# A transformer layer with routed experts on eight cores: the residual kept in the output, the normalized sum added to it there by scatter-adds

## The edit

x1 is stored to `out` and `x1s` goes; all reloads of x1 go, and VectorE's last addition with them. The normalized y is added into `out` by 32 scatter-adds that GpSimd issues between its 1/sqrt steps (it takes the token numbers from the table that the routing uses), in place of 32 plain stores on ScalarE's queue. y has a place for each of the 32 chunks, over both weight buffers, with the loads held to 12 ahead of the statistics. y's zeros are issued in 16 pieces of 1 MB in the last five iterations; before, one piece of 4 MB went out in iteration 31 and three after the last one.

```diff
     def zero_y(e, q):
-            e.dma_start(ys[q * NTOK // 4:(q + 1) * NTOK // 4, :].rearrange(
-                "(p c) (a n) -> p (c a) n", c=8, a=2),
-                zero[:, :].unsqueeze(1).to_broadcast([128, 16, E // 2])).then_inc(y_zero, 16)
+            rows = NTOK // 16
+            e.dma_start(ys[q * rows:(q + 1) * rows, :].rearrange(
+                "(p c) (a n) -> p (c a) n", c=2, a=2),
+                zero[:, :].unsqueeze(1).to_broadcast([128, 4, E // 2])).then_inc(y_zero, 16)
...
     # SyncE, in iteration i
-                    e.dma_start(x1s[c * C:(c + 1) * C, :], xb[c % NX]).then_inc(x1_out[c % NX], 16)
+                    e.dma_start(out[c * C:(c + 1) * C, :], xb[c % NX]).then_inc(x1_out[c % NX], 16)
...
+                if i >= NIT - 5:
+                    for q in range((i - NIT + 5) * 16 // 5, (i - NIT + 6) * 16 // 5):
+                        zero_y(e, q)
...
     # SyncE, behind the iterations
-            for q in range(1, 4):
-                zero_y(e, q)
...
-            e.wait_ge(h_mm, KT2)
-            e.dma_start(x1x, x1v[:, 24:29, :]).then_inc(x1_in[3], 16)
-            e.wait_ge(h_mm, KT2 * (NBLK - 2))
-            e.dma_start(x1h[0], x1v[:, 0:8, :]).then_inc(x1_in[0], 16)
...
-            for c in range(NY):
-                e.dma_start(yt[c], ys[c * C:(c + 1) * C, :]).then_inc(y_in[c], 16)
-            e.dma_start(x1l, x1v[:, 29:32, :]).then_inc(x1_in[4], 16)
-            for c in range(NY, NCH):
-                e.wait_ge(o_out[c % NY], 16 * (c // NY))
-                e.dma_start(yt[c % NY], ys[c * C:(c + 1) * C, :]).then_inc(y_in[c % NY], 16)
+            for c in range(NCH):
+                if c >= NY:
+                    e.wait_ge(fmv_done, c - NY + 1)
+                e.dma_start(yt[c], ys[c * C:(c + 1) * C, :]).then_inc(y_in[c % NY], 16)
...
     # GpSimd, behind the blocks
+            def add_out(c):
+                e.wait_ge(yn_done, c + 1)
+                e.indirect_dma_start(
+                    out[:, :], bass.IndirectOffsetOnAxis(token[:, c, 0, 0:1], 0), yt[c], None,
+                    bounds_check=last_out, compute_op=ALU.add).then_inc(o_out[c % NY], 16)
...
+                if q >= 2:
+                    add_out(2 * q - 4)
+                    add_out(2 * q - 3)
+            for c in range(NCH - 4, NCH):
+                add_out(c)
...
     # ScalarE
-                if i == NCH - 1:
-                    e.wait_ge(v_init, 1)
-                    zero_y(e, 0)
...
-                if c >= 2:
-                    n = c - 2
-                    e.wait_ge(ob_done, n + 1)
-                    e.dma_start(out[n * C:(n + 1) * C, :], yt[n % NY]).then_inc(o_out[n % NY], 16)
...
     # VectorE
-                if c >= 4:
-                    n = c - 4
-                    y = yt[n % NY]
-                    x1c, load = x1_of(n)
-                    e.wait_ge(yn_done, n + 1)
-                    e.wait_ge(x1_in[load], 16)
-                    e.tensor_tensor(y, y, x1c, ALU.add).then_inc(ob_done, 1)
```

More of the change, by code:

```diff
@@ L205, in build @@
     out = dt("out", [NTOK, E], F32, kind="ExternalOutput")
-    x1s = dt("x1s", [NTOK, E], F32, kind="Internal")
     ts_ = dt("ts", [NTOK + NPAD, E], BF16, kind="Internal")
@@ L238, in build @@
         x6 = wB[:, half + KT * 512:2 * half].bitcast(F32).rearrange("p (a n) -> p a n", a=6)
-        x1h = [w.bitcast(F32).rearrange("p (a n) -> p a n", a=8)
-               for w in (w1b[0], w2b[0], w1b[1])]
+        yt = [w.bitcast(F32)[:, n * E:(n + 1) * E] for w in (wA, wB) for n in range(16)]
         scr = sb("scr", [128, 34 * 1024], BF16)
@@ L304, in build @@
         eb2b = [take(E, F32) for _ in range(2)]
-        x1x = take(5 * E, F32).rearrange("p (a n) -> p a n", a=5)
         yo += [take(E, F32) for _ in range(2)]
[L308 to L317, removed]
         Wg2_bf = sb("Wg2_bf", [D, E], BF16)
@@ L435, in build @@
         y_add = [sem(f"y_add{n}") for n in range(NS)]
-        x1_in = [sem(f"x1_in{n}") for n in range(5)]
         y_in = [sem(f"y_in{n}") for n in range(NY)]
         fmv_done, frs_done = sem("fmv_done"), sem("frs_done")
-        yn_done, ob_done = sem("yn_done"), sem("ob_done")
+        yn_done = sem("yn_done")
         o_out = [sem(f"o_out{n}") for n in range(NY)]
         def zero_y(e, q):
-            e.dma_start(ys[q * NTOK // 4:(q + 1) * NTOK // 4, :].rearrange(
-                "(p c) (a n) -> p (c a) n", c=8, a=2),
-                zero[:, :].unsqueeze(1).to_broadcast([128, 16, E // 2])).then_inc(y_zero, 16)
+            rows = NTOK // 16
+            e.dma_start(ys[q * rows:(q + 1) * rows, :].rearrange(
+                "(p c) (a n) -> p (c a) n", c=2, a=2),
+                zero[:, :].unsqueeze(1).to_broadcast([128, 4, E // 2])).then_inc(y_zero, 16)
         def prog_sync(e):
@@ L501, in prog_sync @@
                     e.dma_start(w2b[0], w2s[0:128, :]).then_inc(w2_pre, 16)
-            for q in range(1, 4):
-                zero_y(e, q)
-            for n in range(NX):
-                e.wait_ge(x1_out[n], 16 * count(n, NX))
-            x1v = x1s[:, :].rearrange("(c p) n -> p c n", p=C)
-            e.wait_ge(h_mm, KT2)
-            e.dma_start(x1x, x1v[:, 24:29, :]).then_inc(x1_in[3], 16)
-            e.wait_ge(h_mm, KT2 * (NBLK - 2))
-            e.dma_start(x1h[0], x1v[:, 0:8, :]).then_inc(x1_in[0], 16)
[L512 to L515, removed]
             for n in range(NS):
@@ L656, in prog_gpsimd @@
             blocks_gpsimd(e, cast)
+            token = pay[:, :, :, :].bitcast(U32)
+            last_out = e.to_reg(NTOK - 1)
+            def add_out(c):
[3 more added lines that the diff above has]
+                    bounds_check=last_out, compute_op=ALU.add).then_inc(o_out[c % NY], 16)
             for q in range(NCH // 2):
@@ L672, in prog_gpsimd @@
                                 ).then_inc(frs_done, 1)
+                if q >= 2:
[3 more added lines that the diff above has]
+                add_out(c)
+            for n in range(NY):
+                e.wait_ge(o_out[n], 16 * ((NCH - 1 - n) // NY + 1))
         def blocks_gpsimd(e, cast):
@@ L787, in blocks_gpsimd @@
                 else:
-                    e.wait_ge(y_zero, 64)
+                    e.wait_ge(y_zero, 256)
                 ids = lst[b % NL][:, :, :].bitcast(U32)
@@ L1206, in prog_scalar @@
                                  bias=eb1b[b % 4][:, m:m + 1]).then_inc(h_ev, 1)
[L1208 to L1213, removed]
-                if c >= 2:
-                    n = c - 2
-                    e.wait_ge(ob_done, n + 1)
-                    e.dma_start(out[n * C:(n + 1) * C, :], yt[n % NY]).then_inc(o_out[n % NY], 16)
-            for n in range(NY):
-                e.wait_ge(o_out[n], 16 * ((NCH - 1 - n) // NY + 1))
+            for c in range(NCH):
+                e.wait_ge(frs_done, c // 2 + 1)
+                e.activation(yt[c], yt[c], AF.Identity, bias=rs[:, c % 4, 1:2],
+                             scale=rs[:, c % 4, 0:1]).then_inc(yn_done, 1)
         def routed_s(e, g):
@@ L1535, in prog_vector @@
             blocks()
-            for c in range(NCH + 4):
-                if c < NCH:
-                    e.wait_ge(y_in[c % NY], 16 * (c // NY + 1))
-                    if c >= 4:
-                        e.wait_ge(frs_done, c // 2 - 1)
-                    stats(yt[c % NY], c % 4, fmv_done)
-                if c >= 4:
-                    n = c - 4
-                    y = yt[n % NY]
-                    x1c, load = x1_of(n)
-                    e.wait_ge(yn_done, n + 1)
-                    e.wait_ge(x1_in[load], 16)
-                    e.tensor_tensor(y, y, x1c, ALU.add).then_inc(ob_done, 1)
+            for c in range(NCH):
+                e.wait_ge(y_in[c % NY], 16 * (c // NY + 1))
+                if c >= 4:
+                    e.wait_ge(frs_done, c // 2 - 1)
+                stats(yt[c], c % 4, fmv_done)
         with nc.Block() as block:
```

## The program it belongs to

```python
def reference(x, Wq, Wk, Wv, Wo, Wg1, Wg2, gamma, beta, rw1, rb1, rw2, rb2, ew1, eb1, ew2, eb2):
    # attn: q, k = rope(silu(x @ Wq)), rope(silu(x @ Wk)); linear attention with a causal mask,
    #       gate, layernorm, @ Wo
    x = x + layernorm(attn(layernorm(x)))            # this x is the kernel's x1
    # ffn, on t = layernorm(x):
    logits = silu(t @ rw1 + rb1) @ rw2 + rb2         # 8 experts, the best 2 of each token
    w = softmax(top2(logits))
    eh = silu(einsum('td,edh->teh', t, ew1) + eb1)
    eo = einsum('teh,ehd->ted', eh, ew2) + eb2
    y = t + einsum('te,ted->td', w, eo)
    return x + layernorm(y)
```

## Where the time went without the edit

| | us |
|---|---|
| median of 3 runs | 2347.17 (2215.07 to 2405.75) |
| the profiled execution, its time | 2209.12 |
| its span, slowest core (cores: 2129.4 to 2207.6) | 2207.6 |

### One profiled run, no edit

The page is one execution under the profiler, slowest core; times in us unless marked ns, Lnnn a source line. Parts: engine busy times, 40 slices in busy tenths (PEclk is TensorE's granted clock), DMA queues, the critical chain, the costliest instruction groups (busy, mean ns, idle before and its releaser), DMA issues.

```text
span 2207.6 us, 39527 instructions; the slowest of 8 cores (2129.4 to 2207.6 us)
## 1 busy us (share of the span) xinstructions
PE 1841.9 (83%) x14147; PEld 1124.8 (51%) x14147; DVE 867.6 (39%) x1444; ACT 848.9 (38%) x1442; POOL 1012.3 (46%) x1267
## 2 busy tenths in 40 slices
PE   2889999999999996168997989999999989989700
PEld 1444545445544543145655656666666656656400
DVE  1456665556666563212222212222222222222168
ACT  1566666666666664112212212222222322322123
POOL 3445546566566652334445644333333433332135
PEclk8999999999999997578998999999999999999955
DMA  9999999899978966997988537543236499986598
GB/s 169 187 128 149 147 142 129 123 124 136 134 133 131 137 89 191 224 305 190 234 227 173 97 64 195 169 100 58 50 58 207 59 287 319 297 262 188 141 284 349
DMA packets 106706, 374.51 MB, mean 170 GB/s; under 512 B 31101, under 2 KB 31853, under 8 KB 102932
## 3 DMA queue, kind: packets, MB, share of 16 engines
q0 software_dynamic: 68720, 251.31, 59.5%
q1 hardware_dynamic: 31124, 99.70, 16.3%
q10 hardware_dynamic: 6672, 20.97, 2.7%
HBM read 783.70 MB, written 165.24 MB: 430 GB/s over the span
## 4 chain that ended last, share of the span: by engine, by line
PE 61%; DMA 16%; DVE 9%; issue 6%; POOL 3%; ACT 3%; another core or an unknown queue 1%; DVEq 0%; SPq 0%; POOLq 0%; ACTq 0%
PE pb L1064 11%; PE pa L1047 10%; PE pa L1064 9%; PE pc L1047 9%; PE pb L913 5%; PE pc L820 4%; DVE st L1256 4%; PE pb L820 3%; DMA wB<-x 3%; PE pT L814 2%; DMA wA<-Wv 2%; DMA scr<-ts,lst 2%; PE pa L972 2%; PE pa L820 1%; DMA wA<-w1s,widx 1%
## 5 line engine op out<-in xcount | busy, mean ns | idle before, releaser
L1205 ACT ACTIVATE scr<-pa,eb1b 128x256 bf16<-128x256 f32 (+1 forms) x312 | 139.0, 455 | 729.2 <-PE pa L1047 665.4
L793 POOL DMA_INDIRECT ys<-scr,lst x71 | 128.5, 1810 | 433.4 <-DVE scr L1450 344.6
L1205 ACT ACTIVATE scr<-pc,eb1b 128x256 bf16<-128x256 f32 (+1 forms) x312 | 138.7, 456 | 157.0 <-PE pc L1047 95.4
L1047 PE MATMUL pa<-scr,wB 128*128 128x256 bf16 x1280 | 154.4, 274 | 14.0 <-DMA wB<-ew,widx 13.7
L1047 PE MATMUL pc<-scr,wB 128*128 128x256 bf16 x1280 | 155.5, 273 | 5.8 <-ACT scr L1205 3.9
L1064 PE MATMUL pa<-wB,scr 128*128 128x512 bf16 x640 | 148.4, 392 | 1.5 <-ACT scr L1205 1.5
L1064 PE MATMUL pb<-wA,scr 128*128 128x512 bf16 x608 | 142.2, 393 | 2.6 <-issue 1.8
L1047 PEld LDWEIGHTS pa<-scr,wB 128*128 128x128 bf16 x1280 | 125.8, 98 | 34.0 <-issue 14.8
L1425 DVE COPY scr<-pT 128x1024 bf16<-128x1024 bf16 x32 | 22.1, 691 | 306.7 <-PE pT L1076 184.2
L1064 PE MATMUL pb<-wB,scr 128*128 128x512 bf16 x640 | 141.4, 379 | 0.0
L820 PE MATMUL pc<-wA,scr 128*128 128x512 bf16 x512 | 117.8, 384 | 25.9 <-DVE tmp L1310 9.3
(11 more groups left out here) (198 smaller groups left out, 3399.2 us busy)
## 6 DMA issues: line engine op xcount, KB each, us to landing
w1s<-ew POOLq DMA_DIRECT2D x7, 4096.0 KB, 121.3
w2s<-ew POOLq DMA_DIRECT2D x7, 4096.0 KB, 109.2
wB<-x SPq DMA_DIRECT2D x28, 512.0 KB, 21.1
x1s<-wB SPq DMA_DIRECT2D x28, 512.0 KB, 13.5
ys<-zero SPq DMA_DIRECT2D x3, 4096.0 KB
wB<-ys SPq DMA_DIRECT2D x20, 512.0 KB, 13.0
out<-wB ACTq DMA_DIRECT2D x20, 512.0 KB, 7.1
ts<-scr SPq DMA_DIRECT2D x32, 256.0 KB, 20.2
```

The source lines that it names most:

```text
L793: e.indirect_dma_start(ys[:, :], bass.IndirectOffsetOnAxis(ids[:, j, 0:1], 0), yo[n], None, bounds_check=last_token, compute_op=ALU.add).t ...
L1047: mm = e.matmul(ph[m % 4][:, cols], w1b[weights_of(b)][:, k * DH + m * 128:k * DH + (m + 1) * 128], xT[b % 2][:, k, cols], start=(k == 0), ...
L1205: e.activation(hT[:, m, cols], ph[m % 4][:, cols], AF.Silu, bias=eb1b[b % 4][:, m:m + 1]).then_inc(h_ev, 1)
```

## Timing with the edit

Slower: a run takes 1.8% more time than it did.

The changed kernel takes 2268.24 us (median of 4 runs, 2258.18 to 2280.01). Beside it the kernel before took 2215.07 and 2229.76 us; the ratio on record is 1.0185, 95% interval 1.0135 to 1.0236 (the plain means of these runs give 1.021). It is slower, clear of the noise; whether by more than 2% the interval leaves open. A second measurement, beside other runs of before, gave 1.020 (1.013 to 1.027).

A forecast was written before the change was run, and what follows sets the result against it. The prediction took the tail after the last block to be set by DMA, as much as VectorE. From 2209 us it added 49 at the end and took off 20 at the turn: 2238 us, range 2185 to 2285 us.

The forecast's parts named there:

- plus 49 us at the end: Tail after the last expert block: 32 scatter-adds replacing plain stores make it 160 us, 49 us more than before.
- minus 20 us at the turn: Turn from attention iterations to blocks: zeros moved ahead and no x1 reload give back a third of 57.6 us, 20 us.
- 160 us for this stage: Tail after the last block: taken between 174 us at full scatter-add cost and 145 us if back-to-back ones overlap better.
- 57 us of reads: Tail after the last block: DMA time for reading y's own 16.78 MB, about 57 us.
- the 3.65 us of a lone one: Tail: time of all 16 engines per scatter-add, from two of the same size taking 28.1% of 26 us.
- 57.6 us of waits behind the zeros: At the turn, the chain waits for lists, weights and biases behind y's zeros in full DMA queues, 57.6 us.
- half idle: Attention iterations: DMA was taken to be half idle where three quarters of the zeros move.
- the premise: At the turn: y's zeros fill the DMA queues, so moving three quarters ahead gives back 20 us.

## Review

### Why the prediction came out as it did

The prediction was 2238 us, slightly slower, in a range of 2185 to 2285 us; measured were 2268 us, 1.85% slower. It rested on two terms: plus 49 us at the end, where the additions cost DMA time, and minus 20 us at the turn from the iterations to the blocks, where y's zeros were moved ahead. The first held; the second is the step that failed.

**The main cause: adding in memory.** Each scatter-add of 512 KB occupies the 16 DMA engines for 2.98 us, where the store that it replaces took 1.3 us, and this last stage is bound by DMA (engines busy for 0.93 of it before, 0.95 after). It grew from 109 to 164 us on the median of the eight cores, by as much as the whole span (2165.4 to 2220.4 us). With only the addition taken away, and the scattered writes left as they were, the transfers fell back to 1.3 us, the stage to 108 us and the time to 0.9932 of the kernel before. With direct additions in place of indexed ones each still took 2.99 us. So it is neither the scattering nor GpSimd's queue, but the addition. The Trainium skill, page "DMA: Bandwidth & Descriptors", section "SWDGE vs HWDGE vs iDMA", says that accumulating transfers can only be issued from GpSimd; the traces agree in that all these additions ran in GpSimd's queue, but the queue is not what makes them slow.

**The size of this term.** The prediction forecast 160 us for this stage, from 57 us of reads and scatter-adds somewhat cheaper than the 3.65 us of a lone one. Measured were 164 us. The reads took 64 us and the scatter-adds 95: packed closely they are cheaper than alone, as supposed. That VectorE no longer adds and x1 is no longer reloaded brought next to nothing in this stage: with the addition in memory left out it took 108 us against 109. VectorE waited 84 us for y's loads in this stage:

```profile
DVE st L1232 <- DMA wB<-ys: 53.7, 16, 5.2
DVE st L1232 <- DMA wA<-ys: 29.9, 11, 12.1
```

The loads have to share the engines with the scatter-adds, and the second sixteen take 52.7 us to land. The same page and section of the Trainium skill says that each DMA engine goes round-robin between its queues; the stretched loads agree with that.

**The term that failed: 20 us back at the turn.** The prediction saw 57.6 us of waits behind the zeros and gave a third of them back, because three quarters of the zeros moved ahead, into iterations with DMA "half idle". Measured: nothing came back; on the median of the eight cores the blocks' first matmul starts at 954 us instead of 944 and their first scatter-add at 995 us instead of 989. The runs show three things in place of that gain.

First, another wait took over. The last four of the 16 pieces now stand in SyncE's queue ahead of the load of the first block's second weights, which before went ahead of the large pieces. On the slowest core of each profile it goes out at 910 us instead of 887, lands 38 us after its issue instead of 26, and GpSimd waits for it before it fetches the next weights. With this load put ahead of the zeros again, the waits for the lists came back, and the first matmul came at 950 us, no clear gain.

Second, the last iterations had less room than supposed. DMA was half idle only in their last 40 us, on the slowest core (a share of 0.44; 0.64 on the median core); in the 100 us before, the share was about 0.77. With the zeros there the iterations end at 896 to 901 us on the median core, in six profiles, against 888.5 us in the one without. With one piece in each of the iterations 9 to 24, where DMA is busy all the time, the iterations took 70 us longer.

Third, the premise held only in part. With all zeros that far ahead and none left at the turn, the stretch from the last router matmul to the first matmul of the blocks took 37 us, against 64 us in the changed kernel and 50 us in the kernel before (medians of four cores). That is 13 us less than before, where 20 were forecast, and not all of it need be the zeros; waits of 14.5 us for the scatter of the lists and 15.9 us for the biases stayed.

The zeros alone, on the kernel before, changed nothing: 2212.84 and 2219.88 us, beside 2210.97 to 2226.73 us.

**The sum without that term** is 2209 + 49 = 2258 us. That is within 10 us of the result. The stage grew by 55 us instead of 49, which is 6 of these; the rest is no more than the runs of either kernel differ among themselves.

**What stays open:** whether the order of weights and zeros is worth a few microseconds of the whole time (2246.53 and 2258.96 us with it turned round, against 2258.18 to 2280.01 us, not measured side by side), and whether zeros in the iterations 9 to 24 cost time because the engines are full or because they block SyncE's queue ahead of the loads of x.

### What to carry to other kernels

An addition done by DMA saves an engine's instruction and a reload, but has to be paid in DMA time: 2.98 us of all engines for 512 KB in place of 1.3 us here. Where a stage's DMA share is already high (0.93 here), take that sum first; the VectorE time freed here was worth next to nothing. And when a bulky transfer moves in time, look at what now stands behind it in the same queue, and at the DMA share of the very stretch where it goes.

### What was not expected of the hardware

- An addition into memory costs the same DMA time with indices (2.98 us for 512 KB) and without (2.99 us), and it lowers the rate: beside reads of y, 154 to 280 GB/s with additions against 360 to 426 GB/s with plain scattered writes; additions alone ran at 208 to 217 GB/s.
- Scattered plain writes of 4 KB rows from GpSimd's queue cost the engines no more than stores from ScalarE's queue, 1.3 us for 512 KB either way.
- A rate of 130 GB/s does not mean room: in iterations whose DMA engines were busy all of the time at that rate, 16.8 MB more of zeros raised it to 143 to 149 GB/s and made the iterations 70 us longer.
- Issuing can block: the four last pieces of zeros held SyncE's queue for 18 us, where a single issue otherwise takes 0.3 us.
